# Alternating score and mixing products in a cross-attention stage

**Profiler page.** How to read it: one execution, slowest core, us unless ns; L and a number is a source line. 1 busy time by engine, 2 the same in 40 slices (tenths; PEclk the granted TensorE clock), 3 DMA queues, 4 the chain that set the end, 5 groups by cost and what they waited for, 6 DMA issues and landing times. The chain is left out here.

```text
span 2733.6 us, 48090 instructions
## 1 busy us (share of the span) xinstructions
PE 2590.6 (95%) x17376; PEld 2329.8 (85%) x17376; DVE 1819.8 (67%) x2867; ACT 1351.9 (49%) x2995; POOL 379.0 (14%) x276
## 2 busy tenths in 40 slices
PE   7899999999999999999999999999769999499999
PEld 7888999988999889999899998899757777388887
DVE  7467766677666776667776667766756666346665
ACT  3354555545555445554555555455434443245654
POOL 0311111111111111111111111111033333000000
PEclk9999999999999999999999999999979999669999
DMA  7654445554455544545444555444369999889882
GB/s 223 197 125 113 125 121 122 126 122 124 108 127 125 124 111 123 124 121 130 116 124 116 122 127 124 121 111 118 88 154 195 191 197 195 156 165 192 190 189 74
DMA packets 368044, 379.89 MB, mean 139 GB/s; under 512 B 128076, under 2 KB 275436, under 8 KB 367852
## 3 DMA queue, kind: packets, MB, share of 16 engines
q1 hardware_dynamic: 316732, 357.13, 55.6%
q10 hardware_dynamic: 51120, 20.11, 3.5%
HBM read 162.57 MB, written 72.57 MB: 86 GB/s over the span
## 5 line engine op out<-in xcount | busy, mean ns | idle before, releaser
L686 DVE TENSOR_TENSOR c_parted<-c_prob,c_parted 128x600 fp32r<-128x600 f32 x512 | 400.8, 783 | 406.4 <-ACT c_prob L629 406.4
L625 ACT ACTIVATE c_parted<-c_pair 128x600 fp32r<-128x600 f32 x512 | 344.1, 672 | 257.7 <-PE c_pair L763 256.8
L672 DVE TENSOR_REDUCE c_peak<-c_pair 100x1 f32<-100x724 f32 x512 | 450.0, 905 | 30.0 <-PE c_pair L745 18.6
L763 PEld LDWEIGHTS c_pair<-c_q_stack,c_k_stack 100*128 100x128 f32 (+1 forms) x3072 | 387.2, 185 | 3.9
L777 PE MATMUL c_mix<-c_parted,c_v 128*66 128x200 f32 (+1 forms) x3072 | 375.4, 258 | 1.5 <-DVE c_parted L686 0.8
L763 PE MATMUL c_pair<-c_q_stack,c_k_stack 100*128 100x100 f32 (+1 forms) x3072 | 376.0, 259 | 0.0
L607 ACT ACTIVATE c_v<-c_work 128x512 fp32r<-128x512 f32 x192 | 115.7, 602 | 463.6 <-PE c_work L91 463.6
L629 ACT ACTIVATE c_prob<-c_pair 128x600 f32<-128x600 f32 x512 | 340.9, 666 | 0.0
L777 PEld LDWEIGHTS c_mix<-c_parted,c_v 128*66 128x66 f32 (+1 forms) x3072 | 296.6, 137 | 3.8 <-DVE c_q_stack L677 0.8
L745 PE MATMUL c_pair<-c_k_stack,c_q_stack 96*100 96x362 f32 x1024 | 259.3, 334 | 3.7
L1453 ACT ACTIVATE s_prob<-s_scores,s_shift 106x100 f32<-106x100 f32 x512 | 170.4, 365 | 136.7 <-DVE s_shift L1520 136.7
(11 more groups left out here) (179 smaller groups left out, 5320.9 us busy)
## 6 DMA issues: line engine op xcount, KB each, us to landing
c_k_stack<-c_k_hi SPq DMA_DIRECT2D x1024, 90.2 KB, 2.1
e_stage<-in_ctx SPq DMA_DIRECT2D x32, 1444.0 KB, 6.3
c_k_stack<-c_k_lo SPq DMA_DIRECT2D x512, 90.2 KB, 2.1
c_q_stack<-q_parts ACTq DMA_DIRECT2D x186, 100.0 KB, 3.1
mix_parts<-c_mixed SPq DMA_DIRECT2D x64, 200.0 KB, 3.0
r_parts<-mix_parts SPq DMA_DIRECT2D x50, 256.0 KB, 4.1
s_q_stack<-qk_parts SPq DMA_DIRECT2D x16, 800.0 KB
s_k_stack<-qk_parts SPq DMA_DIRECT2D x16, 800.0 KB
```

The costliest lines, as they stand in the source:

```text
L625: act.activation(parted[i % PR][:, :, 0, :].rearrange("p (a t) s -> p a t s", a=2), logits, ACT.Exp).then_inc(exp_hi_done, 1)
L672: dve.tensor_reduce(peak[:, i:i + 1], pair[i % 2][0:S, :, 0:HALF], AX.XY, ALU.max).then_inc(peak_done, 1)
L686: dve.tensor_tensor(p[:, :, 1, :], prob[i % 2][:], p[:, :, 0, :], ALU.subtract).then_inc(p_lo_done, 1)
L763: last = pe.matmul(pair[i % 2][0:r, t // (CT // 2), col:col + S], k_stack[:, i, t * P:t * P + r], q_stack[:, i, :], start=True, stop=True)
```

**Timings so far.**

| what | value |
|---|---|
| time, median of 3 runs | 2738.37 us (2722.63 to 2748.34) |
| time of the profiled execution | 2735.4 us |
| its span | 2733.6 us |
| TensorE matmul, busy | 2590.6 us (95%) |
| TensorE weight load, busy | 2329.8 us (85%) |
| VectorE, busy | 1819.8 us (67%) |
| ScalarE, busy | 1351.9 us (49%) |
| mean granted TensorE clock | 0.972 |

**Task.**

```python
qh = (layernorm(x) @ wq + bq)      # 32 x 16 heads x 100 x 32
kh = (ctx @ wk + bk)               # 32 x 16 heads x 722 x 32
vh = (ctx @ wv + bv)
scores = softmax(einsum('bhqd,bhkd->bhqk', qh, kh), axis=-1)
attn = einsum('bhqk,bhkd->bhqd', scores, vh)
x = x + tanh(g_xattn) * (concat(attn) @ wo + bo)
...
x = x + tanh(g_ffn) * ffn_attention(layernorm(x))
```

**Patch.** For heads 2 to 15 the score products of head h and the mixing products of head h - 2 become one plan entry; TensorE first does the waits of both and then issues them alternately, a score product, a mixing product, six times. The other engines treat the entry as the scores of h followed by the mixing of h - 2. A half of a key projection (12 products) is cut into four pieces of three products, where it had two of six, and the list of pieces per head is adapted. The four functions only hold code moved from the branches.

```diff
-V_PARTS, K_PARTS = 4, 2
+V_PARTS, K_PARTS = 4, 4
...
-WORK_AFTER = (1, 1, 1, 1, 1, 1, 0, 1, 1, 1, 0, 1, 1, 1, 1, 1, 1, 1)
+WORK_AFTER = (2, 2, 2, 2, 2, 1, 2, 1, 2, 1, 2, 1, 2, 2, 2, 2, 2, 2)
...
     for h in range(H + 2):
-        if 0 < h < H:
+        if h == 1:
             plan.append(("scores", h, 0))
-        if h >= 2:
+        elif 1 < h < H:
+            plan.append(("scores_and_mix", h, 0))
+        if h >= H:
             plan.append(("mix", h - 2, 0))
...
+                elif kind == "scores_and_mix":
+                    await_scores(b, i)
+                    await_mix(b, i - 2)
+                    for t in range(CT):
+                        scored = score(i, t)
+                        mixed_tile = mix_tile(i - 2, t)
+                    scored.then_inc(scores_full, 1)
+                    mixed_tile.then_inc(mix_done, 1)
+
+            def await_scores(b, i):
+                if i % HPT == 0:
+                    pe.wait_ge(shift_done, b * KT + i // HPT + 1)
+                if i < 2:
+                    pe.wait_ge(peak_done, b * H + H - 1 + i)
+                else:
+                    pe.wait_ge(exp_done, b * H + i - 1)
+
+            def score(i, t):
+                col, r = t % (CT // 2) * S, c_rows(t)
+                return pe.matmul(pair[i % 2][0:r, t // (CT // 2), col:col + S],
+                                 k_stack[:, i, t * P:t * P + r], q_stack[:, i, :], start=True, stop=True)
+
+            def await_mix(b, i):
+                g, at = divmod(i, HG)
+                if i == 0:
+                    pe.wait_ge(shift_done, b * KT + KT)
+                    pe.wait_ge(work_lo, work_use("values", CT - 1, b)[1] + 1)
+                if at == 0 and g >= 2:
+                    pe.wait_ge(mixed_done, b * (H // HG) + g - 1)
+                pe.wait_ge(p_lo_done, b * H + i + 1)
+
+            def mix_tile(i, t):
+                g, at = divmod(i, HG)
+                r = c_rows(t)
+                return pe.matmul(mix[g % 2][0:VW, at * 2 * S:(at + 1) * 2 * S], v[0:r, t, i, :],
+                                 parted[i % PR][0:r, t, :, :].rearrange("p a s -> p (a s)"),
+                                 start=(t == 0), stop=(t == CT - 1))
```

More of the change, by code:

```diff
@@ L619, in emit @@
                     ins.then_inc(work_hi, 1)
-                elif kind == "scores":
+                elif kind in ("scores", "scores_and_mix"):
                     act.wait_ge(scores_full, b * H + i + 1)
@@ L687, in emit @@
                                       ).then_inc(p_lo_done, 1)
-                elif kind == "mix" and i % HG == HG - 1:
+                if kind == "scores_and_mix":
+                    i -= 2
+                if kind in ("mix", "scores_and_mix") and i % HG == HG - 1:
                     g = i // HG
@@ L754, in emit @@
                 elif kind == "scores":
[L755 to L760, removed]
+                    await_scores(b, i)
                     for t in range(CT):
[L762 to L765, removed]
+                        last = score(i, t)
@@ L766, in emit @@
                     last.then_inc(scores_full, 1)
                 elif kind == "mix":
[L768 to L774, removed]
+                    await_mix(b, i)
@@ L775, in emit @@
                     for t in range(CT):
[L776 to L779, removed]
+                        last = mix_tile(i, t)
                     last.then_inc(mix_done, 1)
+                elif kind == "scores_and_mix":
+                    await_scores(b, i)
+                    await_mix(b, i - 2)
[4 more added lines that the diff above has]
+                    mixed_tile.then_inc(mix_done, 1)
```

**Effect.** Faster: a run takes 1.5% less time than it did.

The changed kernel takes 2692.2 us (median of 4 runs, 2683.49 to 2698.71) where the kernel before takes 2743.36 us beside it: a ratio of 0.9845, 95% interval 0.9814 to 0.9876. A second set of executions took 2687.69 us where the kernel before took 2735.25 us beside it, a ratio of 0.9827 (0.9804 to 0.9851). It is faster by 1.5 to 1.7%, some 42 to 47 us, where 78 were forecast (2738.37 less 2660); the time lies inside the forecast range.

A forecast was written before the change was run, and what follows sets the result against it. The prediction took TensorE, busy 30.00 of 30.00 us in the cross stage's second phase, as the bound. From 2738.37 us, 85 us saved by alternation less 7 us for late arrivals gave 2660 us, range 2622 to 2712.

The forecast's parts named there:

- The mechanism: Second phase of the cross stage: scores wait for weight loads, mixing products for streams; alternating them saves 85 us.
- The size of a pair: Second phase of the cross stage: by loads alone six pairs need 0.95 us against 1.14, 0.19 us less per step.
- last pair: End of a head's six pairs: loads not hidden of 70 ns (82-column score) and 56 ns (mixing product).
- The deduction for waits: Cross stage, subtraction before the mixing products: 7 us taken off the gain for late arrivals.
- this lead: From a head's last score to its mixing: 2.45 us with one key piece, 2.95 elsewhere; subtraction needs 2.25.
- The rival that the forecast named: Cross stage: pairs keep 190 ns, subtraction 0.1 us late in all 448 steps, 2783 us; slower by over 1%: chance 0.07.

The follow-up runs named there:

- both waits taken away: The changed kernel with the next batch's query loads issued by SyncE and the last batch in the order of the kernel before: 2683.23 us, ratio 0.9809 to the kernel before.

**Why the prediction was right in direction and too large in size.**

**The mechanism was right.** The forecast said that score products wait for their weight loads and mixing products for their streams, so that a strict alternation puts the long load under the long stream. This is the main cause of the gain. Full score products alone started every 0.112 us and mixing products alone every 0.093; with streams of 100 columns in place of 200 mixing products alone started every 0.060 us, so their stream had set the 0.093. Six pairs of a score and a mixing product went from 1.14 to 1.00 us, and an undisturbed batch from 57.62 to 55.66 us. That is 60.4 us over 31 batches (1802.1 to 1741.7 us from the first to the last transpose of the cross stage) in a kernel from which the two waits told below, which the change brought, were taken away. The alternation with the old key pieces took 2711.53 us, a ratio of 0.9894; the finer pieces without the alternation took 2751.61 us, a ratio of 1.0034.

**The size of a pair was the term that failed.** The forecast estimated six pairs at 0.95 us, from 0.85 ns per column of the weight loads, and so a gain of 0.19 us in each of 448 steps, 85 us. They take 1.00 us, the gain is 0.14 us, 60.4 us in all. A full pair costs 0.171 us, not 0.165: the two loads take 0.112 and 0.060 us back to back, not 0.109 and 0.056. And the last score product of a head, whose load of 82 columns was put at 0.07 us, follows the mixing product before it after 0.10 us (1010.72 to 1010.82 in the timeline). This last pair took 0.156 us where 0.126 was forecast, and 0.134 with the mixing streams halved, so it waits for a stream and not for its loads alone. Four full pairs at 0.006 and the last at 0.03 more, less 0.01 at the two ends of the row, are the missing 0.05 us. That a full pair is bound by its loads was tested: with mixing products of 100 columns instead of 200, it still took 0.172 us. The Trainium skill, page "TensorE: Matmul & The Clock Gate", section "LDWEIGHTS (loading the stationary operand)", gives a load as its columns divided by 1.2, in ns. An estimate from that is 107 and 55 ns here, together 162; the trace lies 9 ns above it per pair.

**The deduction for waits was made in the wrong place.** The forecast took off 7 us because the subtraction would come late where a step has a single key piece. In itself the lead there is long enough: with the two waits below taken away, no step of 31 batches waited. The forecast put this lead at 2.45 us; in the trace the first mixing product started 2.73 us after the last score product of its head and the subtraction ended 2.30 us after it, while a step that does wait starts 0.27 us behind the subtraction's end. With the old key pieces, which leave some 2.0 us at two places, TensorE waited 0.26 and 0.24 us there and a batch took 0.7 us more; that is what the finer pieces are for. The waits that did come were two others, and the forecast had neither. In the traces of the changed kernel they cost 22 and 23 us, the lower clock behind some of them included, in the medians of executions with and without them 4.5 us; that 7 lies between is luck.

- The last batch has no key work between its steps. In the order of before its second phase took 20.4 us; alternating, the pairs of every second head waited some 1.0 us for the subtraction of two heads before, and it took 27.3 us, or 33.7 where the clock fell as well.
- ScalarE issues the next batch's query loads between two heads' exponentials. Before the change its longest such issue was 1.36 us and delayed nothing: 4.4 us lay between the last score product of the head that it holds up and that head's first mixing product, where it is 2.7 us now. Since the change issues of up to 2.49 us end in waits of TensorE. Both parts of the change are needed for that. With the finer pieces alone three issues took 2.1 to 2.4 us, and no batch was more than 0.3 us longer than the others; with the alternation alone none took over 1.39 us, and no batch was disturbed. Why long issues came with the finer pieces was not tested. With the loads issued by SyncE the 31 batches took 1741.5 us in the trace where the changed kernel's took 1757.0.

**The sum.** In the traces: 60.4 us from the pairs, less 15.3 us of waits, and of a lower clock behind two of them, in 31 batches (1757.0 less 1741.7), less 6.9 us in the last, is 38.2 us; the spans differ by 36.7 (2733.6 to 2696.9), as the first transpose came 1.6 us later. The medians differ by 51.2 us, or 42 by the ratio: the traced execution of the changed kernel is slower than its median (2698.71 for 2692.2 us), that of the kernel before faster (2735.4 for 2743.36). With both waits taken away the median moved from 2687.69 to 2683.23 us only. What the waits cost in executions without a trace stays open.

**The rival that the forecast named did not occur.** It was that a pair would keep its 190 ns while late subtractions cost 0.1 us in every step. Pairs take 171 ns, and outside the two waits above no step waits.

**What to carry to other kernels.**

Where one kind of product is bound by its weight load and another by its stream, issue them in turn, and cost a pair by the two load slots measured back to back, not by the slope of the loads' durations. Interleaving moves the consumer closer to its producer: list what stands between them on every engine, DMA issues included, and treat the last round, which has no filler, separately. Finer filler work gained nothing by itself here, but it keeps the lead that the interleaving needs, and in the traces it came with longer DMA issues.

**What the runs showed of the hardware that was not expected.**

**Recorded starts can move between neighbours.** With mixing products of 100 columns in place of 200 the distances within a pair were swapped (from a mixing to a score product and on to the next mixing product, 0.107 and 0.064 us became 0.060 and 0.112), and their sum stayed. So the sum was read as the cost here; whether the products themselves begin at the recorded times is not shown.

**A DMA issue can hold its engine.** The third query load usually takes about 0.6 us to issue, but up to 2.49 us on ScalarE's queue in the changed kernel; in the stretch from 1131.58 us SyncE's two key loads took 2.71 us to issue and ended at the same moment as ScalarE's 2.26 us. Why both queues stall together was not tested. The Trainium skill, page "DMA: Bandwidth & Descriptors", section "Issuing engines are not separate DMA queues", says that DMAs of different issuing engines end up on the same 16 DMA engines, and that the choice of the issuer saves only time of its sequencer. The traces agree with the second: SyncE's issues of the same loads still took up to 1.5 us in one trace (0.58 in another), but ScalarE no longer stood. No run here shows the first.

**Waits of about a microsecond can cost the clock as well.** The windows of the last batch's second phase (us; busy PE, PEld, DVE, ACT, POOL; granted clock, DMA share and GB/s), first of the changed kernel, then of its second trace:

```profile
1905.30:1932.60 27.30, 18.52 (x187) 16.97 (x186) 17.15 (x25) 18.39 (x32) 0.00 (x0) 1.00 0.01 2
```

```profile
1898.70:1932.40 33.70, 30.25 (x187) 28.34 (x186) 17.14 (x25) 19.08 (x32) 0.00 (x0) 0.56 0.00 1
```

The same work with the same kernel took 6.4 us more when the granted clock fell to 1.2 GHz, from 1902.6 us on, after TensorE had stood 1.37 us at the head of this phase; in the other trace the clock stayed at 2.4 GHz through a wait of 1.38 us and the seven of about 1.0 us behind it. It fell so in three of the five traces in which the last batch alternates, and in none of the three in which it does not. The waits behind ScalarE's issues show the same. Two windows of the changed kernel, the first behind a wait of 1.61 us, the second behind one of 1.46:

```profile
462.30:467.00 4.70, 4.66 (x31) 4.69 (x31) 2.44 (x4) 1.88 (x4) 0.00 (x0) 0.64 0.44 101
1361.00:1366.00 5.00, 5.00 (x48) 5.00 (x49) 2.96 (x5) 3.66 (x8) 0.00 (x0) 1.00 0.48 109
```

The length of the wait does not decide it alone: behind another wait of 1.46 us, at 1753.2 us, the clock fell too.
